# One decoder layer on one core: rotated rows transposed once, key scores before query scores, and the mixture's first units inside cross attention's last batch

## The chip, the core and the metric

The kernel runs on one NeuronCore of one Trainium2 chip. The metric is device microseconds of one execution. The kernel before takes 3198.44 us, the median of 3 runs (3196.68 to 3204.59). All times below are microseconds unless marked ns. PE is TensorE, DVE VectorE, ACT ScalarE, POOL GpSimd, and SP the engine that does nothing here but wait and issue DMAs.

## The reference, cut to what matters

16 sequences of 256 rows and 512 columns go through one layer. `hd` is 16, there are 32 query heads and 8 key heads, each in two branches; the mixture has 8 experts of width 352, two per row, and a shared expert of width 1408.

```
x = x + diff_attention(layernorm(x))     # q1,q2,k1,k2 rotated (rope); softmax(q1 k1) - lam softmax(q2 k2), times v, times wo
x = x + cross_attention(layernorm(x), ctx, ctx)   # 8 heads over the rows, softmax, times ctx
x = x + mixture(layernorm(x))            # top 2 of 8 experts and a shared one, silu(g) * u, down
```

The kernel keeps float32 accuracy out of products with a shorter operand: each operand is split in a high part, which is the value rounded to the matmul's type, and a low part, which is value minus high part, and three products are summed (high by high, low by high, high by low).

## The kernel before, in words

There are three stages. The first two, differential attention and cross attention, are one program block. `slots()` lists the order: a step of differential attention is (j, q), q from 0 to 5, where j is half a batch (16 query heads), and a step of cross attention is (b, q), q from 0 to 7. For the last steps of the first stage the two are interleaved. Every engine walks this list and calls its own `step` for each entry, so each engine's order is fixed, SP's too. The mixture (`mlp`) is a second block, which begins when all engines have ended the first.

**Differential attention.** Half-batches are called h. Their queries are made three steps of j ahead (AHEAD = 3). An item is one product of 128 rows with 512 columns of the query weights (256 of keys and 128 of values for a key item). An even h brings two key items and two query items, projected in q = 1 to 4 of j = h - 3; an odd h brings two query items in q = 1 and 2. An item goes this way:

- PE projects it (`project_heads`), DVE multiplies by the tables (`rope_products`), POOL adds (`rope_sum`) into `rot_c`.
- ACT rounds it to the high part in `tok` (`hi_part`, L522), POOL subtracts for the low part in `tok` (`lo_part`, L470), so that 8 low and high values of 16 columns lie side by side.
- PE turns `tok` by transposes against an identity (`turn_item`): 8 of 128x128 for a query item, in two banks of `t_ps`, and 4 for a key item in one bank.
- ACT copies each bank to `q_tr` or `k_tr` (`item_out`, L539).

When all items of h are out, SP copies them from SBUF to SBUF into the operands of the scores, `k_st` and `q_st` (`stack_keys`, `stack_queries`), where for each branch the rows are high, high, low for keys and high, low, high for queries. High and low lie next to each other in `q_tr`, so one DMA moves 32 rows and one 16:

```
sp.dma_start(q_st[row:row + PART, h % SLOTS, hb:HALF_H:2, :]...   # 32 rows x 8 heads x 256
sp.dma_start(q_st[row + PART:row + PART + HD, ...]                # 16 rows x 8 heads x 256
```

That is 8 DMAs for the keys of a batch and 8 for the queries of each half-batch. SP issues them in step (j, 5), after it has waited for `st_used`, which PE sets with the product by the values of (j, 4) (L900); this frees the operand's slot. PE needs them for the first query scores of h (`query_scores`, L868), in step (j + 1, 3), where it waits for `q_stacked` and `k_stacked`. In that step PE also turns the negated maxima of another half-batch (`turn_max`), for which it waits on DVE's `negate`. ACT may write the next items to `q_tr` only when the DMAs that read it have landed (`item_out` waits for `q_stacked` of h - 1).

Other DMAs in SP's list: two loads of rows per batch, two loads and two stores of `x1`, three DMAs per j that clear `x_sorted`, and two small ones that place the maxima (`place_max`, L355).

**Cross attention.** A step makes four scores by query (L1485, for the maxima of a later batch, read by DVE), four scores by key (L1495, for the exponentials on ACT, two banks), in turns, query first, and then products with the context and with ones (L1511, L1527). The last batch's results are turned and split, and give the router's logits (L1466, L1546).

**Mixture.** 205 units of PE work: a shared unit is 24 matmuls of gate and up (`gate_up`, L2310) and 12 of down (`down`, L2328). Its weights (768 KB) are loaded by SP, rounded by ACT (`weights_hi`, L2063) and subtracted by DVE (`weights_lo`, L2117). gate_up runs two units ahead of down. The block starts with SP's loads, DVE's choice of experts (`choose`, L2168 to L2193) and the first weights; its tensors have SBUF and PSUM of their own.

## Time and profile before

| | |
|---|---|
| median of 3 runs | 3198.44 us |
| the profiled execution | 3201.6 us |
| its span | 3199.8 us |
| PE busy | 3020.5 us, 94% |
| DVE busy | 2136.0 us, 67% |
| ACT busy | 1626.0 us, 51% |
| POOL busy | 737.4 us, 23% |
| mean granted clock of PE | 0.973 |

Differential attention takes the span from 0 to some 1240 us, cross attention from there to 1917, the mixture the rest. Busy shares are means over stages; for each change the stage counts in which it lies. PE is busy almost all the time, but its matmuls are pipelined, so what a matmul costs is read from the distance of starts, not from its duration. DMA issues show as rows of SPq: the start and the length is the time for which SP is held by the issue, and the transfer goes on after it.

### The profile page before, as it was taken

Reading aid. Unit: us, or ns where it says so; the run is one execution under the profiler, and the core shown is the slowest. Engines: PE = TensorE matmul, PEld = TensorE weight load, DVE = VectorE, ACT = ScalarE, POOL = GpSimd, SP = SyncE. Lnnn points to the kernel's source line nnn. Section 1 sums busy time; section 2 is a strip of 40 time slices with the busy share of each in tenths; the row PEclk is TensorE's granted clock in tenths of the full one; section 3 lists DMA queues with packets and bytes.
Section 4 is the critical chain, followed back from the end, with each engine's and each line's share of the span. In section 5 each row is a group of like instructions: output and inputs, shape, how many; then the busy total and the mean of one; then the engine's idle time right before and its main releaser. Section 6 shows DMA issues by size and latency. Waiting matters only on the chain. (4 is left out here: it accounts for less than half of the span.)

```text
span 3199.8 us, 54077 instructions
## 1 busy us (share of the span) xinstructions
PE 3020.5 (94%) x19362; PEld 2114.6 (66%) x19362; DVE 2136.0 (67%) x4977; ACT 1626.0 (51%) x2781; POOL 737.4 (23%) x852
## 2 busy tenths in 40 slices
PE   4899999999999988999999977999999999999999
PEld 3566666656666654444444426888999999888887
DVE  4777777777777775788888835444666666555543
ACT  2455555555555554466666643334666666433332
POOL 2222222222222221344444321540000000111100
PEclk8899999999999998899999988999999999999999
DMA  4344444544455334577777626973666666766532
GB/s 117 82 92 96 96 102 103 108 91 96 97 106 111 69 79 121 154 214 217 219 208 220 175 96 239 318 268 125 243 247 243 237 239 237 280 223 223 196 126 78
DMA packets 283686, 527.16 MB, mean 165 GB/s; under 512 B 35086, under 2 KB 158734, under 8 KB 278302
## 3 DMA queue, kind: packets, MB, share of 16 engines
q1 hardware_dynamic: 259246, 377.01, 42.6%
q0 software_dynamic: 24176, 146.69, 13.0%
q8 instruction: 159, 2.61, 0.3%
q14 instruction: 105, 0.86, 0.1%
HBM read 294.82 MB, written 130.55 MB: 133 GB/s over the span
## 5 line engine op out<-in xcount | busy, mean ns | idle before, releaser
L556 ACT ACTIVATE d_probs<-d_e 128x512 f32<-128x512 f32 x768 | 417.3, 596 | 419.6 <-PE d_e L845 277.4
L2117 DVE TENSOR_TENSOR f_w_lo<-f_raw,f_w_hi 128x1536 fp32r<-128x1536 f32 (+1 forms) x205 | 349.9, 1707 | 268.9 <-ACT f_w_hi L2063 268.8
L690 DVE CUSTOM_DVE_ANT_0 d_m<-d_m,d_mask_w 128x256 f32<-128x256 f32 x1024 | 402.5, 454 | 72.2 <-PE d_m L868 70.7
L1306 ACT ACTIVATE c_probs<-d_e 128x512 f32<-128x512 f32 x512 | 281.6, 608 | 206.5 <-PE d_e L1495 206.1
L1395 DVE TENSOR_REDUCE c_mx<-d_m 128x1 f32<-128x512 f32 x512 | 320.5, 674 | 80.1 <-PE d_m L1485 79.8
L2310 PE MATMUL f_bank<-f_xh,f_w_hi 128*128 128x512 f32 (+2 forms) x1640 | 341.5, 330 | 22.5 <-DVE f_w_lo L2117 20.0
L2063 ACT CAST f_w_hi<-f_raw 128x1536 fp32r<-128x1536 f32 (+1 forms) x205 | 295.5, 1441 | 122.8 <-PE f_bank L2328 113.2
L2310 PE MATMUL f_bank<-f_xh,f_w_lo 128*128 128x512 f32 (+2 forms) x1640 | 338.7, 329 | 0.0
L2310 PE MATMUL f_bank<-f_xl,f_w_hi 128*128 128x512 f32 (+2 forms) x1640 | 338.0, 328 | 0.0
L2310 PEld LDWEIGHTS f_bank<-f_xh,f_w_hi 128*128 128x128 f32 (+1 forms) x1640 | 263.1, 184 | 56.7 <-issue 22.9
L2310 PEld LDWEIGHTS f_bank<-f_xh,f_w_lo 128*128 128x128 f32 (+1 forms) x1640 | 259.0, 185 | 27.7
L2310 PEld LDWEIGHTS f_bank<-f_xl,f_w_hi 128*128 128x128 f32 (+1 forms) x1640 | 258.8, 185 | 27.6
L2092 ACT CAST f_h_hi<-f_h 128x512 fp32r<-128x512 f32 (+2 forms) x205 | 102.3, 499 | 332.4 <-DVE f_h L2266 332.4
L1495 PE MATMUL d_e<-c_q_st,c_k_st 98*128 98x512 f32 x512 | 220.1, 433 | 13.7 <-ACT c_probs L1306 9.4
L2328 PE MATMUL f_bank<-f_w_hi,f_h_hi 128*128 128x512 f32 (+1 forms) x586 | 229.5, 392 | 1.5 <-DVE f_acc L2140 1.5
L831 PE MATMUL d_e<-d_q_st,d_k_st 50*128 50x512 f32 x768 | 195.4, 503 | 36.0 <-ACT d_probs L556 32.6
L2328 PE MATMUL f_bank<-f_w_lo,f_h_hi 128*128 128x512 f32 (+1 forms) x586 | 229.1, 391 | 0.0
L2328 PE MATMUL f_bank<-f_w_hi,f_h_lo 128*128 128x512 f32 (+1 forms) x586 | 228.2, 389 | 0.0
L1485 PE MATMUL d_m<-c_k_st,c_q_st 96*128 96x512 f32 x512 | 220.4, 439 | 1.3 <-DVE c_mx L1395 1.3
L868 PE MATMUL d_m<-d_k_st,d_q_st 48*128 48x128 f32 (+1 forms) x2048 | 205.4, 298 | 16.7 <-DVE d_mx L690 8.7
L900 PE MATMUL d_o<-d_probs,d_v_sb 128*32 128x512 f32 x1536 | 215.6, 635 | 0.0
L2089 ACT ACTIVATE f_act_g<-f_bank 128x512 f32<-128x512 f32 (+2 forms) x205 | 98.2, 479 | 208.3 <-PE f_bank L2310 208.3
(198 smaller groups left out, 5143.1 us busy)
## 6 DMA issues: line engine op xcount, KB each, us to landing
f_raw<-weights_in SPq DMA_DIRECT2D x88, 768.0 KB, 5.1
d_q_st<-d_q_tr SPq DMA_DIRECT2D x128, 256.0 KB, 5.4
x_sorted_scratch<-d_mask_w SPq DMA_DIRECT2D x78, 256.0 KB, 4.4
f_rows_in<-x_sorted_scratch SPq DMA_DIRECT2D x78, 256.0 KB, 3.0
y_sorted_scratch<-f_acc SPq DMA_DIRECT2D x78, 256.0 KB, 2.5
d_x_sb<-x_in SPq DMA_DIRECT2D x64, 256.0 KB, 4.4
d_q_st<-d_q_tr SPq DMA_DIRECT2D x128, 128.0 KB, 5.1
c_k_st<-c_kh SPq DMA_DIRECT2D x128, 128.0 KB, 3.2
```

What stands on the lines that cost most here:

```text
L556: a.activation(probs[:, g % PSLOTS, gi, :], e_ps[e % 2][:], ACT.Exp, scale=HD ** -0.5).then_inc(e_free[e % 2], 1)
L690: ins = v.tensor_tensor_reduce(half, half, mask_w[:], 1.0, LOWEST, ALU.add, ALU.max, mx[:, h % 2, br, first + a, t:t + 1])
L868: ins = mm(m_ps[slot][:, a * n:a * n + n], q_st[lo:hi, s, first + a, t * P:t * P + P], k_st[lo:hi, par, half * HALF_G + gi, 0:n], start=(a ...
L900: ins = mm(o_ps[to:to + 32, :], v_sb[:, h // 2 % SLOTS, kt, h % 2 * HALF_G + 2 * gp + g2, :], probs[:, g % PSLOTS, 2 * g2 + br, :], start= ...
L1306: a.activation(probs[g % PSLOTS][:, j, :], e_ps[e % 2][:], ACT.Exp, scale=XROWS ** -0.5).then_inc(e_free[e % 2], 1)
L1395: v.tensor_reduce(mx[:, n % 2, i:i + 1], m_ps[s][:], AX_X, ALU.max).then_inc(m_free[s], 1)
L1485: mm(m_ps[s][:], q_st[n % 3][0:96, h, c * P:c * P + P], k_st[n % 3][0:96, h, :], start=True, stop=True).then_inc(m_full[s], 1)
L1495: mm(e_ps[e % 2][:], k_st[n % 3][0:98, 4 * t + j, c * P:c * P + P], q_st[n % 3][0:98, 4 * t + j, :], start=True, stop=True).then_inc(e_ful ...
L2063: a.copy(w_of(w_hi, u), raw_of(u)).then_inc(w_hi_done, 1)
L2117: v.tensor_tensor(w_of(w_lo, u), raw_of(u), w_of(w_hi, u).bitcast(F32), ALU.subtract).then_inc(w_lo_done, 1)
L2310: ins = mm(dst, w[:, col:col + u.width], x[:, at % 2, c, 0:u.tokens], start=(m == 0), stop=(m == len(parts) - 1))
L2328: ins = mm(y_of(u.kind, u.n, t)[:], part[0:u.width, s, t * P:t * P + P], w[0:u.width, at:at + D], start=(u.first and m == 0), stop=(u.last ...
```

## The change

- Differential attention: `hi_part` and `lo_part` are gone, and `tok` with them. PE turns the unsplit `rot_c`: 4 transposes for a query item, 2 for a key item, one bank each. ACT rounds from the bank to the high half of `q_tr` or `k_tr` (`item_out`, one copy per item), and DVE subtracts from the bank into the low half (`item_lo`), two steps after the projection, ahead of the rest of its step. The bank is free after DVE.
- High and low are now in different columns of `q_tr` and `k_tr`, on the same 16 rows of each head and branch. `stack_keys` and `stack_queries` copy 16 rows a time: 24 DMAs for the keys of a batch and 24 for the queries of each half-batch, of the same bytes in all.
- Cross attention: in each step the score by key comes before the score by query.
- Mixture: its tensors get fixed places over those of attention, its banks are attention's, and it has an `opening` that is called in cross attention's last two batches of steps: SP loads weights of five units and the rows of the first block, ACT and DVE split the weights of three, PE does gate_up of units 0 and 1 and down of unit 0. The second block begins with gate_up of unit 2. `choose` and what follows it move behind units 1 to 5. ACT loads two function tables more.

```diff
@@ stack_keys (stack_queries alike)
-                for hb in range(2):
-                    src = 64 * hb + PART * br
-                    sp.dma_start(k_st[64 * br:64 * br + HD, n % 2, hb:GROUPS:2, :].bitcast(F32),
-                                 k_tr[src:src + HD, :, :].bitcast(F32)).then_inc(k_stacked[n % 2], 16)
-                    sp.dma_start(k_st[64 * br + HD:64 * br + HD + PART, n % 2, hb:GROUPS:2, :].bitcast(F32),
-                                 k_tr[src:src + PART, :, :].bitcast(F32)).then_inc(k_stacked[n % 2], 16)
+                for hb in range(4):
+                    src = PART * hb + HD * br
+                    for part, of in enumerate((0, 0, 1)):
+                        row = 64 * br + HD * part
+                        sp.dma_start(k_st[row:row + HD, n % 2, hb:GROUPS:4, :].bitcast(F32),
+                                     k_tr[src:src + HD, 2 * of:2 * of + 2, :].bitcast(F32)).then_inc(k_stacked[n % 2], 16)
@@ scalar, item_out
-            for k, dst in enumerate(to):
-                slot, u = PLACE["item", n, i, k]
-                act.wait_ge(t_full[slot], u + 1)
-                a.copy(dst, t_ps[slot][:].rearrange("p (c q) -> p c q", q=P)).then_inc(t_free[slot], 1)
+            slot, u = PLACE["item", n, i, 0]
+            act.wait_ge(t_full[slot], u + 1)
+            a.copy(dst, t_ps[slot][:, 0:P * dst.shape[1]].rearrange("p (c q) -> p c q", q=P)).then_inc(item_hi, 1)
@@ vector
+        def item_lo(n, i):
...
+            dve.wait_ge(item_hi, index(n, i) + 1)
+            v.tensor_tensor(lo, t_ps[slot][:, 0:P * hi.shape[1]].rearrange("p (c q) -> p c q", q=P), hi.bitcast(F32),
+                            ALU.subtract).then_inc(t_free[slot], 1)
@@ tensor, turn_item
-            pe.wait_ge(tok_lo, index(n, i) + 1)
+            pe.wait_ge(rope_done, index(n, i) + 1)
@@ cross attention, tensor, step
             for j in range(4):
-                if scores:
-                    score_by_query(*scores[j])
                 if g is not None:
                     score_by_key(g, j)
+                if scores:
+                    score_by_query(*scores[j])
@@ mixture, sync
+        def opening(b, q):
+            if (b, q) == (B - 1, 1):
+                sp.wait_ge(tail.st_used, B + 2)
+                sp.wait_ge(tail.xt_stored, 65)
+                for u in shared[:2]:
+                    load_weights(u)
+                load_x(0)
+            if (b, q) == (B, 0):
+                sp.wait_ge(tail.v_used, B + 3)
+                load_weights(shared[2])
+            if (b, q) == (B, 2):
+                for u in shared[RAW:RAW + 2]:
+                    load_weights(u)
@@ mixture, tensor
+        def opening(b, q):
+            if (b, q) == (B, 1):
+                for s in range(2):
+                    pe.wait_ge(tail.m_free[s], used(s) + 1)
+                gate_up(units[0])
+            if (b, q) == (B, 3):
+                gate_up(units[1])
+            if (b, q) == (B, 7):
+                pe.wait_ge(tail.sums_out, B * NT * 2)
+                down(units[0])
```

SP's queue in differential attention, steady state, around the copies for an even h. Before (L370 and L372 are the last key copies, L384 and L386 the query copies, L401 clears, L418 loads `x1`):

```order
L370 DMA d_k_st<-d_k_tr 16x4x256
L372 DMA d_k_st<-d_k_tr 32x4x256
L384 DMA d_q_st<-d_q_tr 32x8x256
L386 DMA d_q_st<-d_q_tr 16x8x256
L384 DMA d_q_st<-d_q_tr 32x8x256
L386 DMA d_q_st<-d_q_tr 16x8x256
L384 DMA d_q_st<-d_q_tr 32x8x256
L386 DMA d_q_st<-d_q_tr 16x8x256
L384 DMA d_q_st<-d_q_tr 32x8x256
L386 DMA d_q_st<-d_q_tr 16x8x256
L401 DMA x_sorted_scratch<-d_mask_w 512x1x128
L418 DMA d_x_sb<-x_in 128x512 x2
```

With the change (L355 places maxima, L372 are the key copies, L385 the query copies, L400 clears, L417 loads `x1`):

```order
L355 DMA d_q_st<-d_nm_t 2x32x128 x2
L400 DMA x_sorted_scratch<-d_mask_w 512x1x128
L372 DMA d_k_st<-d_k_tr 16x2x256 x24
L385 DMA d_q_st<-d_q_tr 16x4x256 x24
L400 DMA x_sorted_scratch<-d_mask_w 512x1x128
L417 DMA d_x_sb<-x_in 128x512 x2
L400 DMA x_sorted_scratch<-d_mask_w 512x1x128
L355 DMA d_q_st<-d_nm_t 2x32x128 x2
```

Between two placings of maxima, 16 copies have become 48, in the same place.

DVE in the step (j, 3) with even j, where it negates the maxima. Before (L690 and its partner are masked maxima, L647 is the split of turned rows, L701 and L703 negate):

```order
L690 ISA d_m,d_mx<-d_m,d_mask_w 128x256
L690 ISA d_mx 128x1
L647 TENSOR_TENSOR d_tr_lo<-d_t,d_tr_hi 128x512
L701 TENSOR_SCALAR d_nm<-d_mx 128x2x32
L703 SCALAR_TENSOR_TENSOR d_nm<-d_mx,d_nm 128x2x32
L684 TENSOR_REDUCE d_mx<-d_m 128x4 x2
```

With the change (L658 is `item_lo`):

```order
L678 ISA d_m,d_mx<-d_m,d_mask_w 128x256
L678 ISA d_mx 128x1
L658 TENSOR_TENSOR d_q_tr<-d_t,d_q_tr 128x4x128
L624 TENSOR_TENSOR d_tr_lo<-d_t,d_tr_hi 128x512
L689 TENSOR_SCALAR d_nm<-d_mx 128x2x32
L691 SCALAR_TENSOR_TENSOR d_nm<-d_mx,d_nm 128x2x32
L672 TENSOR_REDUCE d_mx<-d_m 128x4 x2
```

The subtraction of a query item stands ahead of the negation.

PE at the end of cross attention. Before (L1466 turns rows, L1546 makes logits, L1675 ends the block):

```order
L1527 MATMUL d_t<-c_probs_116,c_ones 32x512 x4
L1466 MATMUL d_t<-d_idf,c_x3n 128x128 x4
L1546 MATMUL d_t<-c_tr_hi,c_gw 128x256 x4
L1546 MATMUL d_t<-c_tr_lo,c_gw 128x256 x4
L1466 MATMUL d_t<-d_idf,c_lg_t 128x32 x2
L1466 MATMUL d_t<-d_idf,c_x3n 128x128 x8
L1546 MATMUL d_t<-c_tr_hi,c_gw 128x256 x4
L1546 MATMUL d_t<-c_tr_lo,c_gw 128x256 x4
L1466 MATMUL d_t<-d_idf,c_lg_t 128x32 x2
L1675 UNCONDITIONAL_BRANCH
```

With the change (L2426 is gate_up of unit 0):

```order
L1456 MATMUL d_t<-d_idf,c_x3n 128x128 x4
L2426 MATMUL d_m<-f_xh_127,f_w_hi_132 128x512 x4
L2426 MATMUL d_m<-f_xh_127,f_w_lo_137 128x512 x4
L2426 MATMUL d_m<-f_xl_129,f_w_hi_132 128x512 x4
L2426 MATMUL d_m<-f_xh_127,f_w_hi_132 128x512 x4
L2426 MATMUL d_m<-f_xh_127,f_w_lo_137 128x512 x4
L2426 MATMUL d_m<-f_xl_129,f_w_hi_132 128x512 x4
L1536 MATMUL d_t<-c_tr_hi,c_gw 128x256 x4
L1536 MATMUL d_t<-c_tr_lo,c_gw 128x256 x4
L1456 MATMUL d_t<-d_idf,c_lg_t 128x32 x2
```

Unit 0 stands ahead of the logits of the last batch but one; behind them follow gate_up of unit 1, the last eight transposes of rows, down of unit 0, and the last logits.

## Rows read from the trace of the kernel before

**Rows 1.** Stretches: busy PE, PEld, DVE, ACT, POOL, granted clock, DMA share, GB/s.
```profile
400.00:800.00 400.00, 381.67 (x2991) 244.58 (x2991) 310.80 (x1105) 224.24 (x425) 96.16 (x118) 0.99 0.47 100
1400.00:1600.00 200.00, 195.39 (x1169) 90.20 (x1161) 168.21 (x291) 130.62 (x252) 87.15 (x97) 1.00 0.75 218
1900.00:1950.00 50.00, 18.20 (x72) 14.18 (x70) 17.95 (x34) 11.01 (x15) 6.05 (x18) 0.59 0.79 277
```
**Rows 2.** Timeline of SP's queue, differential attention: start us, us held, copy.
```profile
175.35 0.66 SPq L370 DMA_DIRECT2D d_k_st<-d_k_tr  x1
...
616.69 0.65 SPq L370 DMA_DIRECT2D d_k_st<-d_k_tr  x1
...
621.26 1.38 SPq L372 DMA_DIRECT2D d_k_st<-d_k_tr  x1
623.39 0.58 SPq L384 DMA_DIRECT2D d_q_st<-d_q_tr  x1
...
655.66 0.66 SPq L384 DMA_DIRECT2D d_q_st<-d_q_tr  x1
```
**Rows 3.** Timeline of PE from the freed slot to the scores.
```profile
615.50 1.06 PE L900 MATMUL d_o<-d_probs,d_v_sb 128*32 128x512 f32 x8
...
641.43 0.56 PE L868 MATMUL d_m<-d_k_st,d_q_st 48*128 48x128 f32 x8
...
642.98 0.33 PE L780 MATMUL d_t<-d_idf,d_nm 128*128 128x128 f32 x1 [0.76 <-DVE d_nm L703]
```
**Rows 4.** Tiles d_k_tr and d_q_st: held ns min/median/max of one copy's issue.
```profile
L370 SPq DMA_DIRECT2D d_k_st<-d_k_tr x64: 592/603/673, 37.6 to 1138.0; - x64
...
L384 SPq DMA_DIRECT2D d_q_st<-d_q_tr x128: 585/858/1999, 49.0 to 1177.6; - x128
L355 SPq DMA_DIRECT2D d_q_st<-d_nm_t x64: 552/578/600, 95.5 to 1232.5; - x64
```
**Rows 5.** DMA issues: count, KB each, median us from issue to landing.
```profile
d_q_st<-d_q_tr SPq DMA_DIRECT2D x128, 256.0 KB, 5.4
...
c_k_st<-c_kh SPq DMA_DIRECT2D x128, 128.0 KB, 3.2
```
**Rows 6.** Timeline of PE: four and eight transposes and what starts behind them.
```profile
603.07 0.66 PE L780 MATMUL d_t<-d_idf,d_tok 128*128 128x128 f32 x4
603.66 0.50 PE L831 MATMUL d_e<-d_q_st,d_k_st 50*128 50x512 f32 x2
...
616.50 1.09 PE L780 MATMUL d_t<-d_idf,d_tok 128*128 128x128 f32 x8
617.52 0.50 PE L831 MATMUL d_e<-d_q_st,d_k_st 50*128 50x512 f32 x2
```
**Rows 7.** Groups of instructions: busy us, mean ns, idle before.
```profile
L647 DVE TENSOR_TENSOR d_tr_lo<-d_t,d_tr_hi 128x512 fp32r<-128x512 f32 x64 | 44.2, 690 | 79.0 <-ACT d_tr_hi L512 78.8
```
**Rows 8.** Timeline of PE and DVE: before the first scores, and where the stages meet.
```profile
61.88 1.12 PE L868 MATMUL d_m<-d_k_st,d_q_st 48*128 48x128 f32 x8 [3.27 <-DMA d_q_st<-d_q_tr]
...
1185.95 1.29 DVE L1364 BATCH_NORM_STATS2 c_stats<-c_x_sb 128x6 f32<-128x512 f32 x2 [3.64 <-DMA c_x_sb<-x_scratch]
```
**Rows 9.** Timeline of PE, cross attention: first and third score by key of a step.
```profile
1505.65 0.40 PE L1495 MATMUL d_e<-c_q_st,c_k_st 98*128 98x512 f32 x1
...
1506.80 0.50 PE L1495 MATMUL d_e<-c_q_st,c_k_st 98*128 98x512 f32 x1
```
**Rows 10.** Timeline of PE, end of cross attention and start of the mixture.
```profile
1916.70 0.39 PE L1466 MATMUL d_t<-d_idf,c_lg_t 32*128 32x32 f32 x2 [0.69 <-ACT c_lg_t L1288]
1937.05 2.05 PE L2310 MATMUL f_bank<-f_xh,f_w_hi 128*128 128x512 f32 x4 [19.96 <-DVE f_w_lo L2117]
...
1944.41 1.07 PE L2310 MATMUL f_bank<-f_xh,f_w_hi 128*128 128x512 f32 x4
...
1952.81 1.15 PE L2310 MATMUL f_bank<-f_xh,f_w_hi 128*128 128x512 f32 x4 [2.57 <-ACT f_act_g L2089]
```
**Rows 11.** Chain that ended last: start us, us, gate_up of two units.
```profile
1961.21 5.44 PE f_bank L2310 x24
1969.38 5.44 PE f_bank L2310 x24
```

More of the change, by code:

```diff
@@ L287, in banks @@
     def banks(i):
-        return 1 if ITEMS[i][0] == "k" else 2
+        return 1
     def uses(j, q, t, m):
@@ new lines, in mlp @@
+    gt = sb("gt", [P, NTILES, GW], F32)
+    rank_sb = sb("rank_sb", [P, NT * E], F32)
+    tri_raw = sb("tri_raw", [P, P], F32)
+    tri = sb("tri", [P, P], BF16)
+    ones = sb("ones", [P, P], BF16)
+    member = sb("member", [P, NTILES, E], BF16)
+    run = [sb(f"run{i}", [P, 16 + NTILES, E], F32) for i in range(2)]
+    rank = sb("rank", [P, NTILES, E], F32)
+    steps256 = sb("steps256", [P, 16], F32)
+    more = sb("more", [P, E, 16], F32)
+    ends = [sb(f"ends{i}", [P, 4 + E], F32) for i in range(4)]
@@ new lines, in mlp @@
+    lt = early[:, 0:NTILES * 32].rearrange("p (i g) -> p i g", g=32)
+    lg = early[:, NTILES * 32:NTILES * 48].rearrange("p (i g) -> p i g", g=16)
+    eq = early[:, NTILES * 48:NTILES * 56].rearrange("p (i g) -> p i g", g=E)
+    rest = early[:, NTILES * 56:NTILES * 64].rearrange("p (i g) -> p i g", g=E)
+    bank = [*seam.m_ps, seam.t_ps[0], *seam.e_ps, seam.o_ps, seam.t_ps[1]]
+    consts, fills = sem("consts"), sem("fills")
+    x_loaded, acc_loaded = [sem(f"x_loaded{i}") for i in range(2)], [sem(f"acc_loaded{i}") for i in range(3)]
@@ new lines, in w_of, with x_free, gate_free, outputs @@
+    def w_of(part, u):
+        return part[u.q % WSLOTS][:, 0:2 * DC * u.width + D]
+    def x_free(at):
+        if at < 2:
+            return 0
+        return last_of[items[at - 2]] + 1
+    def gate_free(u):
+        if u.kind == "S":
+            return u.q
+        return u.q - 1 if u.q - 2 >= E0 else u.q
+    def outputs(u):
+        if u.kind == "S":
+            return bank[0][:], bank[1][:]
+        gu = bank[u.q % 2]
+        return gu[0:u.width, 0:TE], gu[0:u.width, TE:2 * TE]
+    def y_of(kind, n, t):
+        return bank[4 + t] if kind == "S" else bank[4 + 2 * (n % 2) + t]
@@ new lines, in mlp, with fin_at, used @@
+    fin = []
+    for n in range(BEFORE, NB):
+        fin += [(n, t, n % 2) for t in range(TT)]
+        if n - BEFORE < BEFORE:
+            fin += [(n - BEFORE, t, 2) for t in range(TT)]
+    def fin_at(u):
+        if u.kind != "S" or u.n < BEFORE or not 2 <= u.k < 10:
+            return None
+        if u.k < 6:
+            return fin.index((u.n, u.k - 2, u.n % 2))
+        m = u.n - BEFORE
+        return fin.index((m, u.k - 6, 2)) if m < BEFORE else None
+    def used(s):
+        return max(tail.place[B - 1, i][1] for i in range(tail.items) if tail.place[B - 1, i][0] == s) + 1
@@ new lines, in opening, with main @@
+        def opening(b, q):
+            if (b, q) == (B - 1, 2):
+                dve.wait_ge(tail.v_used, B + 2)
+                dve.wait_ge(tail.st_used, B + 2)
+                weights_lo(units[0])
+            if (b, q) == (B - 1, 3):
+                weights_lo(units[1])
+            if (b, q) == (B, 4):
+                hidden(units[0])
+            if (b, q) == (B, 5):
+                hidden_lo(units[0])
+            if (b, q) == (B, 6):
+                weights_lo(units[2])
+        def main():
+            for u in units:
+                q = u.q
+                if q:
+                    hidden(u)
+                    hidden_lo(u)
```

899 lines of the change are left out of this document (453 added, 446 removed).

## The prediction

> **What bounds the kernel now.** I read the stretches first. In the middle of differential attention PE is busy 381.67 of 400 us, in cross attention 195.39 of 200, at a granted clock of 0.99 and 1.00 [rows 1], so PE bounds both, with DVE second (310.80 of 400, 168.21 of 200). Only 1900 to 1950 is bad: PE is busy 18.20 of 50 us, at a clock of 0.59 [rows 1]. The chain that ended last is PE's gate_up and down, 5.44 us of gate_up every 8.17 us [rows 11], so the mixture runs at PE's pace once it has begun. Then I read SP's queue, because the change triples the copies in it. It shows a deadline that the busy shares don't show. For an even h, SP may begin its copies when PE has used the slot (the products at 615.50 [rows 3]); it begins at 616.69 with the keys and goes on with the queries at 623.39 [rows 2]. PE wants the whole at 641.43 [rows 3], 24.7 us after the first issue. This repeats: six pairs of half-batches lie between the key copies at 175.35 and those at 616.69 [rows 2], 73.6 us a pair.
>
> **The change part by part.**
>
> *Transposes, differential attention, PE.* Eight transposes hold PE for 1.02 us until the next work starts, four for 0.59 [rows 6]; so four fewer give 0.43, two fewer 0.21. With 64 query items and 32 key items that is 64 x 0.43 + 32 x 0.21 = 34 us, all on the engine that bounds the stage, 2.1 us a pair. If nothing else changed, this would be the gain.
>
> *Work moved among ACT, POOL, DVE.* ACT loses a rounding and, for query items, a copy; POOL its subtraction. DVE gets a subtraction from a bank: 0.69 us each for 512 columns [rows 7], and about 0.42 for 256, in all 64 x 0.69 + 32 x 0.42 = 58 us over the stage. The cover is DVE's idle time, 22% of it [rows 1], 8 us of each half-batch against 1.8 us of new work. I cost it at nothing, and put 0.5 us a pair for fewer waits of PE on ACT (an estimate, from the 3.4 us a pair in which PE is idle at all [rows 1]).
>
> *The copies, SP.* For an even h, 8 + 8 copies become 24 + 24 behind one start. What does an issue of 16 rows cost? The key copies of 16 rows are held 603 ns, whatever their size (two rows: 578 ns), while the large query copies have a median of 858 [rows 4]. The first seven key issues advance by (621.26 - 616.69) / 7 = 0.653 us each [rows 2]. The new copies are of 16 rows and at most the size of that key copy, so 0.653 is the nearest. The bounds are 0.60 from the smallest copy plus its gap, and, for the queries, 0.91 from the median of the large ones plus its gap. The last of 48 is issued 47 x 0.653 = 30.7 us after the first. It lands 3.2 us later, as the 128 KB copies of cross attention do; 5.4, as the large ones do in a full queue, is the upper bound [rows 5]. I take 3.2, because at this pace the queue never fills. So PE gets its operands 33.9 us after the first issue instead of finding them ready at 24.7: **a new wait of 9.2 us in each pair**. Everything behind that first query score on PE waits with it: the exponentials' scores, the products by values, the projections. Of the 2.1 us of removed transposes, 1.3 (three query items) lie inside this interval and give nothing; 0.8 are outside.
>
> *What the wait drags along.* ACT stops at the same time: it wants to write the next query item to `q_tr`, and this waits for the same landing. DVE's item_lo waits for ACT, and stands ahead of the negation. PE already waits 0.76 us for that negation [rows 3]; now it comes after a rounding, a split and two subtractions that start only at the landing, some 1 us more. And after a pause PE's clock is low: behind the idle 19.96 us at 1937.05 a gate_up took 1944.41 - 1937.05 = 7.36 us instead of 5.44, a loss of 1.9 [rows 10, 11]. The two overlap in part; I take 2.0 us a pair (bounds 0 and 3.5).
>
> *Sum for a pair.* 9.2 - 0.8 - 0.5 + 2.0 = +9.9 us. There are 14 such pairs (h = 4 to 30), +139. The pair of h = 2 comes while the pipeline still fills and has 5 us more slack, +3. The first scores of all wait for the copies already, 3.27 us [rows 8]; 16 more issues are 10.4 us, less about 4.5 for the shorter way of the items and an emptier queue: +6. The odd half-batches have no keys: 24 issues from 655.66 end at 670.7, land by 674, and their scores are due at about 678; no wait, with 4 us in hand. Where the stages meet, DVE waits 3.64 us for a load that SP issues behind the last query copies [rows 8]; these take 15.7 instead of some 8.2 us, +7. **Differential attention: +155.**
>
> *Key score first, cross attention.* From the first to the third score by key of a step lie 1.15 us [rows 9]: the third waits for the first's exponential. The same matmuls stand between them after the swap, and what is won ahead of the first is lost behind the last. I take 0, between -9 and +5 (all of PE's waits for query banks gone; 0.2 us more in one step of eight).
>
> *The opening of the mixture.* Cross attention's last row on PE is at 1916.70, the first gate_up at 1937.05, and gate_up of unit 2 begins at 1952.81 [rows 10]. In the change, gate_up of unit 0 and 1 and down of unit 0 fill pauses of PE in that tail. The tail's own end is a chain over DVE, POOL and ACT; unit 2's weights stand in it on ACT and DVE, and delay it by about 1 us. The new block then starts with gate_up of unit 2 at about 1921, 32 us earlier, and one down (8.17 - 5.44 = 2.7 us) is done: -34.6. Of this I give back 1.9 for the low clock behind the barrier, and 2 for the weights of unit 5, which SP issues behind 16 other DMAs. The choice of experts ends some units later relative to the mixture, but nothing wants it for another 25 units. ACT's two further table loads lie in its idle time. **-31**, bounds -36 and -25.
>
> **Sum:** 155 + 0 - 31 = +124 us on the profiled execution's 3201.6: 3325.6. The median of the runs is 3.2 lower, so I predict 3322.
>
> **A rule against the trace.** The issues of 16-row copies hold SP for 603 ns [rows 4], and 48 of them take longer than the slack. The Trainium skill ("DMA: Bandwidth & Descriptors", section "Issuing engines are not separate DMA queues") says that the time on the sequencer to initiate a DMA is usually small relative to the DMA itself. By that rule the tripled number would stay hidden and only the gains would be left; it is the first rival below. The trace speaks against it here: 0.6 us of issue stand beside 3.2 us of transfer, and transfers overlap while issues don't.
>
> **The rivals.**
>
> *The copies stay hidden (faster).* It needs an issue of 16 rows in under (24.7 - 3.2) / 47 = 0.46 us. For it: stores elsewhere on SP show that an issue can be short, and the new key copies have half the descriptors. Against it: 592 ns is the least of 64 key copies, and copies of two rows are held 578 [rows 4]. Then PE gains 34 us, and the opening 31: 3198.4 - 65 = 3133. Chance 0.13.
>
> *The wait is small and cancels.* An issue near 0.5 us leaves some 2 us a pair: 14 x 1.5 + 10 - 31, about 3198. Chance 0.05.
>
> *The copies cost more (slower still).* If the query copies stay at their present 0.91, the last lands 24 x 0.653 + 23 x 0.91 + 3.2 = 39.8 us after the first issue; the pair is +15.8, the sum 221 + 16 - 31 = +206, and the time 3404. Against it: the 858 ns comes from the queue being full with 256 KB copies, and a quarter of that is moved now. Chance 0.07.
>
> *The main case*, 3322, has 0.75. With its bounds: at 0.60 us an issue and nothing dragged along, the pair is 28.2 + 3.2 - 24.7 - 1.3 = +5.4, the sum 76 + 12 - 36 = +52, or 3250; at a landing of 5.4 and 3.5 dragged along, 11.4 - 1.3 + 3.5 = +13.6, the sum 190 + 20 - 25 = +185, or 3383.
>
> **How the numbers follow.** The range 3240 to 3420 holds the main case and the dear one, and leaves out the first two rivals, 0.18. A measurement of this kernel tells 0.3% (10 us) from no change. Faster by more than that: the first rival, 0.13. Within it: part of the second, 0.03. Slower: the rest, 0.84.
>
> **What would show it.** In SP's queue, 48 issues in a row 0.65 us apart, and at their end PE's query score with a wait of some 9 us for `d_q_st` or `d_k_st`, 14 times; ACT's wait for the same DMA. The pair should be 83.5 us long instead of 73.6. Transposes of `d_rot_c`, 4 in 0.4 us. The stretch of cross attention should be as long as before. The mixture's unit 2 should start about 4 us behind the last logits, and its end lie 31 us nearer to cross attention's. An issue under 0.46 us, or no wait of PE for those copies, would make the prediction wrong; so would a pair longer than 73.6 for another reason, such as PE waiting on DVE for a bank.

## The result, and the profile after

The change makes the kernel slower: 3352.09 us median (3349.52 to 3354.13, 4 runs) against 3200.91 us, a ratio of 1.0471 with a 95% interval of 1.0455 to 1.0488, or +151 us. The profiled execution has a span of 3347.7 us, 147.9 more than that of before. These 147.9 us divide at marks that both traces have:

| stretch | before | after | difference | forecast |
|---|---|---|---|---|
| up to the key copies for h = 2 | 100.95 | 109.09 | +8.1 | +6 |
| from there to those for h = 4 | 74.40 | 79.15 | +4.8 | +3 |
| 13 pairs, to the copies for h = 30 | 13 x 73.75 | 13 x 84.34 | +137.6 | 13 x 9.9 = +129 |
| from there to cross attention's first score | 105.1 | 125.9 | +20.8 | 9.9 + 7 = +17 |
| cross attention | | | -4.9 | 0 |
| from its last sums to the mixture's even pace | | | -18.5 | -31 |

The stretches show where PE stopped. Here are three of differential attention, around one pair's wait (start:end, length, busy PE, PEld, DVE, ACT, POOL, granted clock, DMA share, GB/s):

```profile
400.00:800.00 400.00, 342.01 (x2615) 215.81 (x2615) 286.10 (x1028) 174.40 (x330) 54.67 (x79) 0.92 0.41 85
...
633.90:644.50 10.60, 0.00 (x0) 0.00 (x0) 0.00 (x0) 0.00 (x0) 0.00 (x0) 0.65 0.66 113
644.50:652.00 7.50, 6.74 (x40) 3.80 (x42) 4.57 (x15) 4.63 (x10) 0.00 (x0) 0.58 0.44 125
652.00:668.00 16.00, 15.69 (x132) 10.10 (x130) 13.83 (x45) 7.26 (x14) 1.39 (x3) 1.00 0.42 82
```

PE is busy 342 us of 400 where it was busy 382 [rows 1]. In the 10.6 us no compute engine does anything; in the 7.5 us behind them the mean granted clock is 0.58, so PE works for most of them at the lower of its two levels (0.5). What all of them wait for stands in SP's queue:

```profile
611.01 16.16 SPq L372 DMA_DIRECT2D d_k_st<-d_k_tr  x24
627.29 15.29 SPq L385 DMA_DIRECT2D d_q_st<-d_q_tr  x24
642.62 0.60 SPq L400 DMA_DIRECT2D x_sorted_scratch<-d_mask_w  x1
```

48 issues follow each other without a gap, 31.6 us for 48 or 0.658 us each; before, the 16 that begin at 616.69 [rows 2] were through after 14 us. In the mean of the 14 pairs the last of the 48 is issued 31.5 us after the first. PE, ACT and DVE go on when the last has landed (start, us, and in brackets the idle time and what ended it):

```profile
644.53 1.12 PE L858 MATMUL d_m<-d_k_st,d_q_st 48*128 48x128 f32 x8 [10.63 <-DMA d_q_st<-d_q_tr]
...
646.83 0.48 PE L770 MATMUL d_t<-d_idf,d_nm 128*128 128x128 f32 x1 [0.73 <-DVE d_nm L691]
```

```profile
644.51 0.59 ACT L518 CAST d_q_tr<-d_t 128x512 fp32r<-128x512 f32 x1 [12.11 <-DMA d_q_st<-d_q_tr]
```

```profile
645.13 0.69 DVE L658 TENSOR_TENSOR d_q_tr<-d_t,d_q_tr 128x512 fp32r<-128x512 f32 x1 [11.64 <-ACT d_q_tr L518]
```

The page's groups sum this up (busy us, mean ns | idle before, what ended it): 185.6 us of PE's idle time are ended by the query copies. They are 16 waits: 20.7 us ahead of the very first scores, 8.1 for h = 2, and 14 between 10.3 and 12.3 us, 11.2 in the mean.

```profile
L858 PE MATMUL d_m<-d_k_st,d_q_st 48*128 48x128 f32 (+1 forms) x2048 | 216.3, 311 | 207.4 <-DMA d_q_st<-d_q_tr 185.6
```

The transposes did become fewer. PE's timeline has four of `d_rot_c` for a query item, 0.58 us until the next work, and two for a key item, 0.37 us, where eight and four took 1.02 and 0.59 [rows 6]:

```profile
615.37 0.66 PE L770 MATMUL d_t<-d_idf,d_rot_c 128*128 128x128 f32 x4
615.95 0.50 PE L821 MATMUL d_e<-d_q_st,d_k_st 50*128 50x512 f32 x2
...
680.75 0.44 PE L770 MATMUL d_t<-d_idf,d_rot_c 128*128 128x128 f32 x2
681.12 0.50 PE L821 MATMUL d_e<-d_q_st,d_k_st 50*128 50x512 f32 x2
```

At the end of cross attention PE now has this (the last rows of cross attention, then gate_up of units 2, 3, 4 and 6):

```profile
2084.38 0.28 PE L1456 MATMUL d_t<-d_idf,c_lg_t 32*128 32x32 f32 x2 [0.70 <-ACT c_lg_t L1277]
2089.20 2.05 PE L2426 MATMUL d_m<-f_xh,f_w_hi 128*128 128x512 f32 x4 [4.54 <-ACT f_act_g L2146]
...
2101.85 1.20 PE L2426 MATMUL d_m<-f_xh,f_w_hi 128*128 128x512 f32 x4 [1.62 <-DVE f_h L2350]
...
2113.10 2.05 PE L2426 MATMUL d_m<-f_xh,f_w_hi 128*128 128x512 f32 x4 [5.50 <-ACT f_act_g L2146]
...
2133.40 1.07 PE L2426 MATMUL d_m<-f_xh,f_w_hi 128*128 128x512 f32 x4
```

Unit 2 starts 4.8 us behind the last logits, as forecast, instead of 36 [rows 10]. But two more waits follow. DVE chooses experts from 2094.68 to 2101.1, and only then multiplies the hidden values of unit 2, for which PE waits 1.62 us:

```profile
2094.68 0.68 DVE L2256 TENSOR_TENSOR f_acc<-f_acc 128x512 f32<-128x512 f32 x1
...
2101.11 0.68 DVE L2350 TENSOR_TENSOR f_h<-f_act_g,d_m 128x512 f32<-128x512 f32 x1
```

And ACT stands at the rounding of unit 5's weights, with the activation that PE needs behind it; SP issued that load behind 16 others:

```profile
2108.01 1.47 ACT L2123 CAST f_w_hi<-f_raw 128x1536 fp32r<-128x1536 f32 x1 [5.56 <-DMA f_raw<-weights_in]
2109.50 1.28 ACT L2185 ACT_TABLE_LOAD   x1
2110.79 0.26 ACT L2185 ACTIVATE f_ex<-f_dz 128x64 f32<-128x64 f32 x1
2111.06 1.28 ACT L2146 ACT_TABLE_LOAD   x1
2112.36 0.60 ACT L2146 ACTIVATE f_act_g<-d_m 128x512 f32<-128x512 f32 x1
```

```profile
2092.38 5.81 SPq L1951 DMA_DIRECT2D f_acc<-x_scratch  x8
2098.23 13.39 SPq L1945 DMA_DIRECT2D f_raw<-weights_in  x4
```

Between the rounding and the activation stand the two function tables that the change adds and the exponential of the choice, 2.9 of the 5.50 us.

From the last logits to gate_up of unit 6 it is 49.0 us; before it was 1985.5 - 1916.7 = 68.8 (gate_up of unit 6 starts at 1985.53 there).

### The profile page after: what moved, and what is told of

The parts are those of the page before. It is cut to its first block and busy times, and to the rows that moved or that the text cites. A ratio compares the mean times of both kernels' runs of the same rounds, so it can differ in the third digit from the quotient of the medians.

```text
span 3347.7 us, 53959 instructions
## 1 busy us (share of the span) xinstructions
PE 3012.5 (90%) x19042; PEld 2086.5 (62%) x19042; DVE 2159.3 (64%) x5073; ACT 1545.8 (46%) x2623; POOL 630.0 (19%) x756
## 5 line engine op out<-in xcount | busy, mean ns | idle before, releaser
L858 PE MATMUL d_m<-d_k_st,d_q_st 48*128 48x128 f32 (+1 forms) x2048 | 216.3, 311 | 207.4 <-DMA d_q_st<-d_q_tr 185.6
L2426 PE MATMUL d_m<-f_xh,f_w_hi 128*128 128x512 f32 (+2 forms) x1640 | 343.3, 332 | 12.4 <-ACT f_act_g L2146 10.0
L2426 PE MATMUL d_m<-f_xl,f_w_hi 128*128 128x512 f32 (+2 forms) x1640 | 339.6, 329 | 0.0
L2426 PE MATMUL d_m<-f_xh,f_w_lo 128*128 128x512 f32 (+2 forms) x1640 | 339.6, 329 | 0.0
L858 PEld LDWEIGHTS d_m<-d_k_st,d_q_st 48*128 48x128 f32 x2048 | 168.8, 204 | 226.6 <-DMA d_q_st<-d_q_tr 190.5
L2426 PEld LDWEIGHTS d_m<-f_xh,f_w_hi 128*128 128x128 f32 (+1 forms) x1640 | 263.7, 185 | 47.6 <-issue 10.5
L2426 PEld LDWEIGHTS d_m<-f_xh,f_w_lo 128*128 128x128 f32 (+1 forms) x1640 | 259.6, 185 | 28.0
L2426 PEld LDWEIGHTS d_m<-f_xl,f_w_hi 128*128 128x128 f32 (+1 forms) x1640 | 259.6, 185 | 27.9
L454 POOL TENSOR_TENSOR d_attn<-d_part 128x128 f32<-128x128 f32 x128 | 59.0, 461 | 924.0 <-DVE d_part L708 924.0
L658 DVE TENSOR_TENSOR d_q_tr<-d_t,d_q_tr 128x512 fp32r<-128x512 f32 x64 | 44.2, 691 | 251.5 <-ACT d_q_tr L518 251.4
L2350 DVE TENSOR_TENSOR f_h<-f_act_g,d_m 128x512 f32<-128x512 f32 (+2 forms) x205 | 109.3, 533 | 133.3 <-PE d_m L2426 118.3
```

The source lines that it names most:

```text
L858: ins = mm(m_ps[slot][:, a * n:a * n + n], q_st[lo:hi, s, first + a, t * P:t * P + P], k_st[lo:hi, par, half * HALF_G + gi, 0:n], start=(a ...
L2426: ins = mm(dst, w[:, col:col + u.width], x[at % 2][:, c, 0:u.tokens], start=(m == 0), stop=(m == len(parts) - 1))
```

## The experiments

"Opening" below is the time from PE's last sums of cross attention (its last product with `c_ones`) to down of unit 4, where the mixture has its even pace in all kernels: 95.4 us before, 77.0 with the change. A "pair" is the mean distance of 14 successive starts of the key copies, h = 4 to 30.

**1. The rows alone** (`rows_only`: the kernel before with every edit of the change to differential attention and what hangs on its semaphores, and none to the order of the scores or to the mixture).

> The kernel before with the differential attention of the change alone (one transposition of the rotated rows, split out of the bank, 24 + 24 copies); cross attention and the mixture as before. Theory A (the copies' issue on SP's queue sets the pair): the pair of half-batches is 84.3 us as in the changed kernel instead of 73.6, PE's wait for the query copies 10 to 11 us, and the time is 3201 + 171 less up to 4 at the start of cross attention, 3367 to 3372; the changed kernel's 3352 then leaves 15 to 20 us as the gain of the mixture's opening and the order of the scores. Theory B (the opening is worth the forecast 31 us and something in cross attention takes part of it back): 3380 to 3385.

3371.75 us, ratio 1.0532 (1.0512 to 1.0553); pair 84.27 us, waits of PE for the query copies of 10.89, 10.45 and 12.20 us in three successive pairs. This is theory A: differential attention costs alone what the trace of the change shows. The difference of the two ratios, 0.0061 or some 20 us with an interval of 8 to either side, is the gain of the other two parts.

**2. The copies alone, and how many** (`split_48`, `split_40`, `split_32`). In the kernel before, only the copies are cut; nothing is moved between engines. For the queries, in all three:

```
-                for hb in range(2):
-                    src = 64 * hb + PART * br
-                    sp.dma_start(q_st[row:row + PART, h % SLOTS, hb:HALF_H:2, :] ...
-                    sp.dma_start(q_st[row + PART:row + PART + HD, h % SLOTS, hb:HALF_H:2, :] ...
+                for hb in range(2):
+                    for part, of in enumerate((0, 1, 0)):
+                        row, src = 64 * br + HD * part, 64 * hb + PART * br + HD * of
+                        for c in range(2):
+                            sp.dma_start(q_st[row:row + HD, h % SLOTS, hb + 8 * c:8 * c + 8:2, :] ...
```

The keys have 24 copies in the first, 16 in the second, 8 as before in the third.

> The kernel before with its 8 + 8 copies cut into 24 + 24 of 16 rows, the same sizes as in the changed kernel and the same bytes in all; transposes, roundings and subtractions stay on their engines. Theory A (issue): 48 issues of 0.65 us and a landing of about 3 us end 34 us after the first, PE is ready after 24.7, so the pair waits 9 to 11 us and is 84 to 87 us long; time 3360 to 3400. Theory C (the time comes from the split that moved to DVE and stands ahead of the negation of the maxima; the copies are hidden): 3195 to 3215, pair 73.6. Theory D (more bytes or descriptors in flight, not issue): the same wait, but the issues stretch above 0.7 us while the queue is full.

> As split_48, but the keys in 16 copies instead of 24: 40 behind one start. Theory A, with a threshold: the last lands 39 x 0.653 + 3.2 = 28.7 us after the first, 4.0 us behind PE's 24.7; with up to 2 us dragged along the pair is 77.5 to 80 us, the time 3260 to 3300. Theory E (each further copy costs the same 0.36 us of the pair, no threshold): 24 further copies, +8.6 us a pair, 3320 to 3330.

> As split_48, but the keys in 8 copies as before: 32 behind one start. Theory A: the last lands 31 x 0.653 + 3.2 = 23.4 us after the first, within PE's 24.7; the pair stays at 73.6 to 74.5 us, and only the first scores and the place where the stages meet are later, 3205 to 3225. Theory E (0.36 us for each further copy): +5.8 us a pair, 3285 to 3295.

| copies behind one start | time, us | ratio (interval) | pair, us |
|---|---|---|---|
| 16 (before) | 3204.3 | 1 | 73.75 |
| 32 | 3261.85 | 1.0189 (1.0172 to 1.0206) | 76.98 |
| 40 | 3330.61 | 1.0405 (1.0387 to 1.0423) | 81.61 |
| 48 | 3406.08 | 1.0636 (1.0618 to 1.0653) | 86.66 |

With every instruction of PE, ACT, DVE and POOL unchanged, the cut copies alone cost 202 us: theory C falls. The last of the 48 is issued 31.4 us after the first, 0.67 us each, so theory D, issues of more than 0.7, falls too. The pair was expected at 84 to 87 us and the time at 3360 to 3400, which it passes by 6. PE stops here ahead of another instruction than expected: at the transposes of `d_attn`, since ACT, which waits 10.74 us for the copies, has not freed the bank:

```profile
656.21 1.09 PE L779 MATMUL d_t<-d_idf,d_attn 128*128 128x128 f32 x4 [10.39 <-ACT d_q_tr L538]
```

From 32 to 48 the pair grows by 0.58 and 0.63 us a copy, close to the time that SP holds between two issues; from 16 to 32 by only 0.20. So there is a threshold, but it lies lower than I had put it, and the numbers expected of `split_40` and `split_32` were missed (3260 to 3300 and 3205 to 3225). Theory E, the same price for each copy, met `split_40` within 1 us (3320 to 3330) and missed `split_32` by 23 (3285 to 3295); the growth of 0.20 against 0.58 and 0.63 speaks against it. The trace of `split_32` shows why. First SP:

```profile
641.79 0.65 SPq L370 DMA_DIRECT2D d_k_st<-d_k_tr  x1
...
646.37 0.59 SPq L372 DMA_DIRECT2D d_k_st<-d_k_tr  x1
648.49 15.92 SPq L385 DMA_DIRECT2D d_q_st<-d_q_tr  x24
```

then ACT and PE:

```profile
666.47 1.07 ACT L538 CAST d_q_tr<-d_t 128x512 fp32r<-128x512 f32 x2 [2.30 <-DMA d_q_st<-d_q_tr]
```

```profile
667.20 0.63 PE L779 MATMUL d_t<-d_idf,d_attn 128*128 128x128 f32 x4 [1.95 <-ACT d_q_tr L538]
```

Two things were left out of the expectation. Behind eight key copies SP has a gap of 1.5 us, since ACT has not yet written the last query item. And the first to want the landing is not PE's score but ACT, which overwrites `q_tr` with the next item: 23.1 us after the first issue in the kernel before, not 24.7. In this kernel an item fills both banks of `t`, so PE's next transposes stop as well. The copies land 24.7 us after the first issue, and ACT waits 2.30. In the change an item has one bank, and there PE does reach its score.

**3. Fewer copies with the change's other edits** (`merged_12`). DVE writes the products with the four heads of a block innermost, POOL adds them in this order, so that 64 partitions of the transposed tile are 16 rows of four heads, and a copy fills 16 whole rows:

```
-            by_cos = rot_c[:, i % 2, 0:h * HD].rearrange("p (h d) -> p h d", d=HD)
+            by_cos = rot_c[:, i % 2, 0:h * HD].rearrange("p (c d g) -> p g c d", g=4, d=HD)
...
-                for hb in range(4):
-                    src = PART * hb + HD * br
-                    for part, of in enumerate((0, 1, 0)):
-                        sp.dma_start(q_st[row:row + HD, h % SLOTS, hb:HALF_H:4, :] ...
+                for part, of in enumerate((0, 1, 0)):
+                    row = 64 * br + HD * part
+                    sp.dma_start(q_st[row:row + HD, h % SLOTS, :, :].bitcast(F32),
+                                 q_tr[64 * br:64 * br + 64, 4 * of:4 * of + 4, :].bitcast(F32)) ...
```

> The changed kernel with 6 + 6 copies instead of 24 + 24: the rotated rows are written with the four heads of a block innermost, so that 64 partitions of the transposed tile are the 16 rows of four heads and one copy fills 16 whole rows. The same bytes, the same transposes, roundings and subtractions on the same engines as in the changed kernel. Theory A (issue on SP): 12 issues are 8 us, the wait is gone, and only the gain of fewer transposes is left: a pair of 71.0 us (73.6 - 2.1 - 0.5), 34 to 40 us less than before in differential attention, and with the opening's 18 us a time of 3140 to 3160. Theory C (the split moved to DVE, ahead of the negation, holds the pair): pair still over 73.6 us, time above 3185. Risk: rotated rows are written with a stride of 16 bytes on DVE and POOL, which could make those operations longer.

3156.85 us, ratio 0.9860 (0.9839 to 0.9881), pair 71.66 us. Same bytes, same engines, a quarter of the issues, and the time lies 195 us below the change's and 44 below before's. Theory A. But of the 44 us only 22 lie in differential attention, where I had expected 34 to 40: cross attention's first score is at 1217.27 instead of 1239.22. The pair is 0.66 above the forecast 71.0, and two waits for a landing are longer than before: PE's ahead of the very first scores (9.13 us, before 3.27) and DVE's for the load where the stages meet (7.27, before 3.64). PE's waits for the negated maxima and for other maxima of DVE went from 6.1 to 16.3 us between 400 and 1000: DVE is later now. These are PE's first query scores of a pair, without a wait, and the transposition of the negated maxima:

```profile
628.59 0.56 PE L854 MATMUL d_m<-d_k_st,d_q_st 48*128 48x128 f32 x8
...
630.61 0.33 PE L766 MATMUL d_t<-d_idf,d_nm 128*128 128x128 f32 x1 [1.23 <-DVE d_nm L687]
```

and here is the group of the first product of DVE, whose output now has a stride of 16 bytes (before: 691 ns):

```profile
L643 DVE TENSOR_TENSOR d_rot_c<-d_m,d_rope_sb 128x512 f32<-128x512 f32 x64 | 71.0, 1109 | 75.7 <-PE d_m L783 74.2 <-POOL d_rot_c L458 1.5
```

**4. The opening, the order of its loads, and the order of the scores** (`opening_only`: before with the mixture's part alone; `opening_first`: that, with one load moved ahead of the block's first load and two ahead of `load_x(1)`; `swap_only`: before with `score_by_key` ahead of `score_by_query`).

```
         def main():
+            load_weights(shared[5])
             sp.dma_start(early[:, 0:NTILES * 32] ...
...
+            load_weights(shared[6])
+            load_weights(shared[7])
             load_x(1)
```

> The kernel before with the mixture's opening of the change alone (its memory, its loads, splits and products inside cross attention's last batch, the choice of experts behind five units). Theory F (from the changed kernel's trace: PE waits 5.5 us more for the weights of the sixth unit, with 1.9 us of low clock behind it, and 1.6 us for DVE, busy with the choice of experts): 18.5 us less than before, 3180 to 3187. Theory G (the forecast 31 us are there, and the change loses 12 us of them in cross attention's tail because of its other order of scores): 3168 to 3173.

> As opening_only, and SP issues the weights of the sixth, seventh and eighth unit ahead of its other loads of the new block instead of behind 16 of them. Theory F: PE's wait of 5.5 us ahead of gate_up of the fifth unit goes, and the half-clock stretch behind it with it: 6 to 9 us less than opening_only. Theory H (the transfers, not the queue's order, are late, or DVE's choice of experts takes over the wait): within 3 us of opening_only.

> The kernel before with only the order of the scores of cross attention changed (score by key ahead of score by query in each of the four places of a step). The forecast: no change, between -9 and +5 us. Theory J (the 5 us by which cross attention is shorter in the changed kernel are the swap's): 5 us less than before, all of it in cross attention, most at its start. Theory K (they come from where the stages meet, which is later and emptier in the changed kernel): within 2 us of before.

`opening_only`: 3181.05 us, ratio 0.9936 (0.9916 to 0.9956), opening 78.8 us, with the waits of 4.51, 1.43 and 5.42 us at the same places as in the change. So the missing 12 us are the opening's own, not the other order's, as theory F has it. `opening_first`: 3179.21 us, ratio 0.9935 (0.9915 to 0.9955). The two can't be told apart by their times; the opening is 75.1 us in its trace, 3.7 less, about half of what F said. The wait for the weights is gone, and another has grown (PE and DVE):

```profile
1928.32 2.07 PE L2439 MATMUL d_m<-f_xh,f_w_hi 128*128 128x512 f32 x4 [4.70 <-DVE f_h L2363]
```

```profile
1921.15 0.69 DVE L2269 TENSOR_TENSOR f_acc<-f_acc 128x512 f32<-128x512 f32 x1 [2.08 <-DMA f_tri_raw<-causal_in]
```

The choice of experts waits for small loads that now stand behind 768 KB of weights, and holds up DVE's hidden values for PE longer: this is the second half of theory H.

`swap_only`: 3199.93 us against 3200.8, ratio 0.9997 (0.9984 to 1.0010): no change, as forecast. The shorter cross attention of the change is not the swap's: `rows_only`, which has no swap, takes 606.0 us from the first to the last score by query against before's 609.5 and the change's 604.6. Most of the difference lies in its start. In the change it is this stretch; the same work takes 56.8 us at a clock of 0.67 in the trace of before, and 53.0 at 0.81 in that of `opening_first`, whose program is before's up to there:

```profile
1410.50:1463.60 53.10, 44.49 (x202) 20.60 (x198) 33.95 (x64) 20.21 (x37) 9.78 (x10) 0.80 0.36 91
```

So these 4 us are no more than the scatter of the granted clock from one execution to the next; `swap_only`'s own trace takes 49.9 us for the stretch, at a clock of 0.92, and its median is before's all the same. Behind the start, from the first score by key to the last sums, the six traces with the new order take 597.2 to 598.8 us, the seven with the old one 598.9 to 600.1. The order seems to gain some 1 us, too little for the medians to show.

**5. The version that the runs point to** (`tail_fix`: `merged_12` with unit 5 to 7's weights behind the four small loads and ahead of the twelve large ones, the choice cut in two, and its exponential with the two table loads one unit later; `pool_permute`: `merged_12`, where DVE writes contiguously and GpSimd's addition permutes into `tok`, so that GpSimd and no longer DVE waits until that buffer is free; `both_fix`: both).

```
             sp.nop().then_inc(y_stored, 1)
+            for u in shared[5:8]:
+                load_weights(u)
             load_x(1)
...
-                if q == 1:
-                    choose()
+                if q in (1, 2):
+                    choose(q - 1)
+                if q == 2:
                     find_members()
```

```
+            c, s = (ap.rearrange("p (g c d) -> p g c d", g=4, d=HD) for ap in (rot_c[:, i % 2, 0:w], rot_s[:, 0:w]))
+            g.tensor_tensor(turned_rows(i, w).rearrange("p (c d g) -> p g c d", g=4, d=HD), c, s, ALU.add) ...
```

> merged_12, and in the mixture's opening two more edits: the weights of the sixth to eighth unit are issued behind the four small loads and ahead of the twelve large ones, and the choice of experts is cut in two, one expert of the two behind each of two units, with all that follows it one unit later. Theory F (two waits of PE, 1.75 us for DVE and 4.53 us for the weights, with 1.9 us of low clock behind the second, are what the opening gives back of its gain): both go, and the third down of the mixture comes 8 us earlier against the end of cross attention, 49 instead of 57.2 us; time 3147 to 3151. Theory H (DVE is the bound of this stretch, and the wait moves once more, as in opening_first): less than 4 us.

> merged_12, but GpSimd writes the permuted order when it adds the two products, so that the three products of DVE have contiguous outputs again (692 and 414 ns instead of 1109 and 640). DVE gets 70 us back over the stage. Theory L (the pair of 71.6 us is 0.6 above the forecast 71.0 because DVE has become late): pair 71.0, time 3147 to 3151. Theory M (DVE's longer products lie in its idle time): pair 71.5 to 71.6, time within 3 us of merged_12. The addition on GpSimd may take up to twice its 1.28 us; nothing waits for it within that.

> tail_fix and pool_permute together, the best version that the runs point to: with F and M 3148 us, with F and L 3140, with H and M 3155; against before 0.981 to 0.986.

`tail_fix`: 3148.18 us, ratio 0.9842 (0.9828 to 0.9855). Down of unit 2 starts 49.0 us behind the last sums, 8.2 less than in `merged_12`, and the opening is 66.6 us. Both waits are gone, though the runs don't tell how much of this is the order of the loads, the cut choice or the later table loads. The 8.2 us are read from traces: the ratios of `tail_fix` and `merged_12` overlap. What is left are these two waits, for the start of the new block and for the counts:

```profile
1897.70 2.05 PE L2426 MATMUL d_m<-f_xh,f_w_hi 128*128 128x512 f32 x4 [4.54 <-ACT f_act_g L2144]
...
1934.09 1.20 PE L2426 MATMUL d_m<-f_xh,f_w_hi 128*128 128x512 f32 x4 [0.74 <-DVE f_h L2349]
```

`pool_permute`: 3151.02 us, ratio 0.9854 (0.9838 to 0.9869), which overlaps with `merged_12`; the pair is 71.33 us, between the two theories. Its trace shows what holds it up: in 8 of the 14 pairs PE's granted clock falls to half for a few microseconds behind the first query scores, in `merged_12` in none. From these scores to the next product by `wo` PE takes 6.6 to 6.8 us in the other six pairs, less than the 6.9 of `merged_12`, and 7.9 to 8.5 in the eight. GpSimd's permuting addition takes 1291 ns, where the plain one took 1277 in the changed kernel:

```profile
L465 POOL TENSOR_TENSOR d_tok<-d_rot_c,d_rot_s 128x512 f32<-128x512 f32 x64 | 82.7, 1291 | 191.3 <-DVE d_rot_s L650 191.3
```

`both_fix`: 3139.77 us (3133.02 to 3143.67), ratio 0.9807 (0.9794 to 0.9821), 60 us faster than before and 212 faster than the change; 3140 was expected with theories F and L. It settles what the two single runs left open, since its interval lies clear of both of theirs: by the medians the opening's edits gain 11 us on top of `pool_permute`, and the permutation on GpSimd 8 us on top of `tail_fix`, which speaks for theory L and against M. PE's share in the middle of differential attention is that of before again, and the stage ends 31 us earlier (cross attention's first score at 1208.1):

```profile
400.00:800.00 400.00, 381.55 (x2988) 240.48 (x2988) 326.99 (x1167) 200.96 (x380) 62.81 (x90) 0.99 0.60 105
```

## Why the prediction was right or wrong

**The copies: right in mechanism, size 7% low.** The issue took 0.658 us in the pair shown (forecast 0.653), and in the mean of the 14 pairs PE's first query score, which goes on when the last copy has landed, starts 34.1 us after the first issue (33.9). PE's wait was 11.2 us in the mean instead of 9.2, because PE arrived 22.9 us after the first issue, not 24.7: the transposes removed ahead of it, 1.3 us of them forecast as gaining nothing, turned into wait. Seen from the pair, the landing is 34.1 - 24.7 = 9.4 us late (forecast 9.2); with the forecast 1.3 for the transposes and ACT's relief outside, the measured +10.6 leaves 2.5 us dragged along, where I had 2.0 with bounds of 0 and 3.5. This 2.5 is a remainder, not measured by itself. Of its two forecast parts only the clock shows. The "some 1 us more" for the negation did not come: PE waits 0.73 us for it, as it waited 0.76 before [rows 3]. What the clock does is read from the first query scores to the next product by `wo`. Here is this way in two pairs of before (the second begins at 641.43 [rows 3]), and its end in the pair of the change that begins at 644.53:

```profile
347.74 0.56 PE L868 MATMUL d_m<-d_k_st,d_q_st 48*128 48x128 f32 x8
...
355.02 1.15 PE L797 MATMUL d_m<-d_wo_hi,d_tr_hi 128*128 128x512 f32 x4
...
650.23 1.17 PE L797 MATMUL d_m<-d_wo_hi,d_tr_hi 128*128 128x512 f32 x4
```

```profile
653.27 1.17 PE L787 MATMUL d_m<-d_wo_hi,d_tr_hi 128*128 128x512 f32 x4
```

Before, it takes 7.3 us in eight of the 14 pairs and 8.4 to 8.8 in the six in which the clock falls to half for a few microseconds, 7.9 in the mean. With the change it takes 8.5 to 9.5 us in all 14, 9.1 in the mean, although four transposes (0.4 us) are gone from it: 1.7 of the 2.5 us. The rest stays open. `split_48` shows that the copies suffice, and `merged_12` that the rest of this part gains more than it costs. It is not free: even in `pool_permute`, where DVE's products are as short as before, PE's waits for the negated maxima are 11.0 us between 400 and 1000 instead of 6.1, so the subtraction ahead of the negation is felt once the copies are out of the way.

**The gain of fewer transposes** is real once the copies don't hide it: the pair falls by 2.1 us in `merged_12`. That this is just the forecast 2.1 is in part luck. The way above takes 6.9 us there, in all pairs at the full clock, so 0.6 us of the mean, the cost of before's six slow pairs, is the clock's and not the transposes'. The 0.5 us for ACT's relief did not come on top: between 400 and 1000, PE's waits for ACT fall by 8.5 us, and those for DVE rise by 12.1.

**Prologue and the place where the stages meet**: +8.1 and +10 (the +20.8 of the table less a pair) for a forecast of +6 and +7. Ahead of the first scores I had counted 16 more issues; h = 0 has keys and queries, so they are 32, of which a pause of 6 us between the two groups hides a part. Where the stages meet, DVE's wait for the load is 9.98 us instead of 3.64, so the step that I forecast at +7 is +6.3; the rest of the +10 stays open:

```profile
1353.45 0.69 DVE L1353 BATCH_NORM_STATS2 c_stats<-c_x_sb 128x6 f32<-128x512 f32 x1 [9.98 <-DMA c_x_sb<-x_scratch]
```

Differential attention in all: +171 for +155.

**The order of the scores: right**, no change in its own run that the times can tell.

**The opening: the step that failed.** "Of this I give back 1.9 for the low clock behind the barrier, and 2 for the weights of unit 5" was -31 us with bounds of -36 and -25; it came to -18.5, outside them. Up to the start of unit 2 and with one down done, the forecast nearly held: -32.6 of -34.6, since the start lies 29.9 us nearer and a down of 2.7 us is done. Then it gives back 2.7 us for gate_up of unit 2 at the low clock; 1.6 for DVE, whose choice of experts stands ahead of the hidden values; 8.2 for the weights of unit 5 (forecast 2), of which 5.5 are the wait and 2.7 a second gate_up at the low clock; and 1.6 for the counts and the rest. I had said of the choice that nothing wants its result for 25 units. That is true of its result, but not of the 6.4 us that it holds DVE. And I had costed the late load by its queue, not by the engine that stands in order behind it and by the clock that falls once more. "ACT's two further table loads lie in its idle time" failed with it: ACT's idle time lies ahead of the late rounding, and the loads and the exponential stand behind it, so 2.9 of the 5.5 us are theirs. `tail_fix` takes both waits away and gets 8.2 us back in its trace; there the same two loads lie ahead of an activation for which PE does not wait.

**The sum** came out within its range, +151 for +124, with the errors of differential attention and of the opening of the same sign, 16 and 12 us, and the 5 us of cross attention against them. **The rivals**: with an issue of 0.658 us the first two fall. The third, 0.91 us for the queries, falls with them: cut to 64 KB, the 24 query copies are issued in 15.3 us. Its reason, a queue filled by large copies, stood in its own "against".

**The rule against the trace.** Issue stays at 0.6 us for 64 KB copies that land in 2.4 us by the page of the changed kernel, and 12 copies of the same bytes in place of the 48 are worth 195 us:

```profile
d_q_st<-d_q_tr SPq DMA_DIRECT2D x768, 64.0 KB, 2.4
```

The Trainium skill ("DMA: Bandwidth & Descriptors", section "Issuing engines are not separate DMA queues") calls that time usually small relative to the DMA. For one such copy it is a quarter; for the 48 copies of this case on one queue it is all but the last 2.5 us of 33.5.

## What to carry to other kernels

Count the issues behind each start, not only the bytes: in these traces n copies on one queue land no sooner than n times the issue plus one landing, and the deadline is that of the first engine that wants the landing, which may be the one that overwrites the source. If a layout needs many small copies, permute it in a pass that exists already, so that one copy takes many rows. Whether it does as well to issue a part of the copies from another engine's queue was not tried here. When work is pulled ahead, look at what stands in order behind it on ACT and DVE: a load that is late for a rounding is late for the activation behind it.

## What the hardware showed that I had not expected

- A product of DVE whose float32 output has a stride of 16 bytes takes 1109 ns for 128x512 instead of 691, 1.6 times as long; the same stride on the output of GpSimd's addition costs 14 ns of 1277. The Trainium skill ("SBUF — State Buffer", section "Door 1: The DMA port swizzle") states lines of 16 bytes, with a penalty for each access that crosses to a new one; DVE's time agrees with it, GpSimd's doesn't show it.
- The merged copies move the same bytes in fewer packets (214702 on this queue against 259246 before), and yet land in 8.9 us instead of 5.4 for copies of 256 KB before, with a DMA share of 0.59 to 0.61 between 400 and 800 instead of 0.47:

```profile
d_q_st<-d_q_tr SPq DMA_DIRECT2D x192, 256.0 KB, 8.9
```

  They write 16 partitions from 64, where the old ones wrote 32 or 16 from as many. Which of the sides is slower was not tried.
- Behind the wait of 10.63 us shown above, PE worked at a mean clock of 0.58 for 7.5 us, and the way to the next product by `wo` takes 8.5 to 9.5 us in all 14 pairs. In the kernel before, without such a wait, the clock fell at the same place in 6 of 14 pairs, and in `merged_12` in none. The gate_up behind the 5.50 us of idle time in the mixture took 8.1 us instead of 5.44.
